# Routed experts on sorted token slots in place of every expert on every token

## What was changed

The shared expert runs once per image as before, but with tokens as rows of its result; it is added to the residual and written to the output. The routed part is sorted: each token's normalised row, its 8 expert weights and its number are written, once for each of its two experts, to a slot in DRAM by an indirect transfer from GpSimd (24 of them, each waiting for the one before to land). Slot numbers come from counting matmuls and small VectorE steps. Then 16 tiles of 256 slots are worked: the first 256 slots of each expert, and eight more whose expert and first slot are read from a table made at run time; the weights of these eight are loaded again by that number and split in the tail. A tile's slots are loaded, transposed and split, go up and down, are scaled by the slot's weight and added to the output's rows in DRAM by two indirect adding transfers (32 in all, each waiting for the one before to land). The slot array, of 10,512 rows of 1,060 bytes, is filled with spare rows by 41 plain transfers while attention runs. A step per image that transposed the residual for the output is gone. The engines' order of the last stage is that of tail().

```diff
+SLOTS = 256
+REGION = 5 * SLOTS
+SPARE = NE * REGION
+N_ROWS = SPARE + SLOTS + 16
+RW = D + NE + 1
+N_OUT = B * TP + SLOTS
+MORE = 8
+TILES = NE + MORE
+N_FILL = SPARE // SLOTS + 1
+
+N_PIECES = 6 + 1 + NE
+PIECES = [("lat", "v0"), ("o0", "o0"), ("r", "fv"), ("q1", "k1"), ("v1", "o1"), ("eb", "gate")]
...
+                           ("gl", ("gl", b)), ("gate", ("gate", b)), ("cwT", ("cwT", b)), ("rk", ("rk", b)),
+                           *((("scat"), ("scat", b, n)) for n in range(2 * NC))):
+            yield at + AT[name] + (AT["SCAT_STEP"] * step[2] if name == "scat" else 0), step
+        at = AT["SH"] + b * AT["SH_STEP"]
+        yield at, ("sa", b)
+        yield at + 0.1, ("sb", b)
+        yield at + AT["SH_STEP"] + 0.2, ("sd", b)
+    yield AT["tot"], ("tot",)
+    yield AT["tr"], ("tr0",)
...
         yield step
-    for b in range(B):
-        for e in range(NE + 1):
-            yield ("expert", b, e)
-            if b == 0 and e + 4 <= NE:
-                yield ("split", 10 + e)
-
-
-
-V_STEPS = {"tok", "xt", "lat", "p1", "mT", "pv", "wo", "fk", "kv", "v1", "kvm", "z", "o", "wo1", "gate", "cwT"}
-A_STEPS = {"q", "k", "v", "p2", "xf", "r", "q1", "k1", "qe", "ke", "kT", "xx", "gl"}
+
+
+def tail():
+
+    for t in range(TILES):
+        yield ("tile", t)
+        if t < 3:
+            yield ("split", 12 + t)
+        elif t - 3 < MORE:
+            yield ("refill", t - 3)
+
+
+
+V_STEPS = {"tok", "xt", "lat", "p1", "mT", "pv", "wo", "fk", "kv", "v1", "kvm", "z", "o", "wo1", "gate", "cwT",
...
+        def load_slots(t):
+            if t >= 2:
+                sp.wait_ge(meta_ok, t - 1)
+                if t > 2:
+                    sp.wait_ge(tr_full, t - 2)
+            if t < NE:
+                src = slots[REGION * t:REGION * t + SLOTS]
+            else:
+                at = sp.value_load(tab[0:1, 1, t - NE:t - NE + 1], min_val=0, max_val=SPARE)
+                src = slots[bass.ds(at, SLOTS)]
+            sp.dma_start(xs[:, t % 2].rearrange("p h w -> p (h w)"),
+                         src.rearrange("(p h) w -> p (h w)", h=2)).then_inc(s_xs[t % 2], 16)
+
         def move_max(i):
             sp.wait_ge(v_free, FREE_NO["mT", i] + 1)
             for part in range(2):
...
+            elif kind == "fill":
+                n = step[1]
+                sp.dma_start(slots[SLOTS * n:SLOTS * n + SLOTS], spare).then_inc(s_rows, 16)
+            elif kind == "split":
+                load_piece(loaded)
+                loaded += 1
+            elif kind == "sd":
+                b = step[1]
+                sp.wait_ge(v_free, FREE_NO[step] + 1)
+                sp.dma_start(out[TP * b:TP * b + TP].rearrange("(t p) d -> p t d", p=TC), X[:, b]).then_inc(s_base[b], 16)
+            elif kind == "tr0":
+                sp.wait_ge(s_scat, 16 * B * 2 * NC)
+                sp.wait_ge(s_base[0], 16)
+                sp.wait_ge(s_base[1], 16)
+                for t in range(2):
+                    load_slots(t)
+        for step in tail():
...
-                def down(b, e):
-
-                    n = (NE + 1) * b + e
-                    wh, wl = We[e]
...
-                    pe.wait_ge(h_ok, n + 1)
-                    for m in range(2):
-                        for c in range(2):
-                            a = 4 * D + D * c + 128 * m
-                            ins = exact(ACC[:, m, 0:TP], wh[:, a:a + 128], wl[:, a:a + 128],
-                                        ehh[:, n % 2, c], ehl[:, n % 2, c], False, e == NE and c == 1)
-                    ins.then_inc(down_done, 1)
...
-                for up, full, free, at in ((UP_A, ma_full, ma_free, 0), (UP_B, mb_full, mb_free, D)):
-                    if n:
-                        pe.wait_ge(free, n)
-                    for m in range(2):
-                        for c in range(2):
-                            a = 2 * D * c + at + 128 * m
-                            ins = exact(up[:, m, 0:TP], wh[:, a:a + 128], wl[:, a:a + 128],
-                                        XMh[:, b, c], XMl[:, b, c], c == 0, c == 1)
-                    ins.then_inc(full, 1)
-                if e:
-                    nc_ = NE * b + e - 1
-                    if nc_:
-                        pe.wait_ge(mc_free, nc_)
-                    a = W_COLS["sel"][0] - W_COLS["eb"][0] + 128 * (e - 1)
...
+            elif kind == "sd":
+                b = step[1]
+                pe.wait_ge(v_free, FREE_NO["cwT", b] + 1)
+                pe.wait_ge(h_ok, b + 1)
+                u = unit(step)
+                wh, wl = We[0]
+                bias_h, bias_l = w("eb", 0)
+                for t in range(NC):
+                    dst = flat(u)[0:TC, D * t:D * t + D]
+                    pe.matmul(dst, cwx[:, b, tok(t)], bias_h, start=True, stop=False)
+                    pe.matmul(dst, cwx[:, b, tok(t)], bias_l, start=False, stop=False)
+                    for c in range(2):
+                        a = 4 * D + D * c
+                        ins = exact(dst, ehh[:, b % 2, c, tok(t)], ehl[:, b % 2, c, tok(t)], wh[:, a:a + D], wl[:, a:a + D],
+                                    False, c == 1)
...
+        def down(t):
+
+            n = B + t
+            wh, wl = We[1 + t % NE]
+            pe.wait_ge(h_ok, n + 1)
+            if t:
+                pe.wait_ge(y_ok, t)
+            else:
+                finished(0, n_big - 1)
+            for h in range(2):
+                for c in range(2):
+                    a = 4 * D + D * c
+                    part = slice(128 * h, 128 * h + 128)
+                    ins = exact(ACC[:, h, 0:D], ehh[:, n % 2, c, part], ehl[:, n % 2, c, part], wh[:, a:a + D], wl[:, a:a + D],
+                                c == 0, c == 1)
+            ins.then_inc(down_done, 1)
+
...
+            t = step[1]
+            wh, wl = We[1 + t % NE]
+            if t < NE:
+                pe.wait_ge(w_lo, len(PIECES) + t + 2)
+            else:
+                pe.wait_ge(more_lo, t - NE + 1)
+            if t:
+                pe.wait_ge(tr_lo, t)
+                pe.wait_ge(ma_free, t)
+            else:
+                pe.wait_ge(v_free, FREE_NO["tr0",] + 1)
+                finished(0, n_big - 3)
+            up(UP_A, 0, wh, wl, XSh[:, t % 2], XSl[:, t % 2], SLOTS).then_inc(ma_full, 1)
+            if t + 1 < TILES:
+                pe.wait_ge(s_xs[(t + 1) % 2], 16 * ((t + 1) // 2 + 1))
+                if t:
+                    pe.wait_ge(tr_lo, t)
+                else:
+                    for n in range(2):
+                        finished(1, len(RINGS[1]) - 1 - n)
+                slot_major(TR, t + 1).then_inc(tr_full, 1)
+            if t:
+                pe.wait_ge(mb_free, t)
+            else:
+                finished(0, n_big - 2)
+            up(UP_B, D, wh, wl, XSh[:, t % 2], XSl[:, t % 2], SLOTS).then_inc(mb_full, 1)
+            if t:
+                down(t - 1)
...
+        def weigh(t):
+
+            act.wait_ge(down_done, t + 1)
+            act.wait_ge(meta_ok, t + 1)
+            if t < 2:
+                for b in range(2, B):
+                    act.wait_ge(s_base[b], 16)
+            else:
+                act.wait_ge(s_add, 32 * (t - 1))
+            for h in range(2):
+                ins = act.activation(Y[:, t % 2, h], ACC[:, h, 0:D], ACT.Identity, scale=cws[:, t % 4, h:h + 1])
+            ins.then_inc(y_ok, 1)
...
+            elif kind == "tile":
+                t = step[1]
+                n = B + t
+                act.wait_ge(ma_full, t + 1)
+                act.wait_ge(h_ok, n - 1)
+                if t < NE:
+                    act.wait_ge(w_hi, len(PIECES) + t + 2)
+                else:
+                    act.wait_ge(more_hi, t - NE + 1)
+                for m in range(2):
+                    ins = act.activation(es[:, n % 2, m, 0:SLOTS], UP_A[:, m, 0:SLOTS], ACT.Silu,
+                                         bias=bcol[:, 1 + t % NE, m:m + 1])
                 ins.then_inc(ma_free, 1)
+                if t + 1 < TILES:
+                    act.wait_ge(tr_full, t + 1)
+                    if t:
+                        act.wait_ge(mb_full, t)
+                    act.activation(XSh[:, (t + 1) % 2], TR[:, :, 0:SLOTS], ACT.Copy).then_inc(tr_hi, 1)
+                if t:
+                    weigh(t - 1)
+                if t == TILES - 1:
+                    weigh(t)
+            elif kind == "refill":
+                i = step[1]
+                p = N_PIECES + i
+                _, hi, _, _ = piece(p)
+                act.wait_ge(s_stage[p % 2], 16 * (p // 2 + 1))
+                act.wait_ge(down_done, i + 1)
+                act.activation(bcol[:, 1 + i], stage[:, p % 2, EXPERT:XW], ACT.Copy)
+                act.activation(hi, stage[:, p % 2, 0:EXPERT], ACT.Copy).then_inc(more_hi, 1)
...
+            elif kind == "scat":
+                _, b, n = step
+                at, done = NC * (n % 2) + n // 2, SCAT_NO[step]
+                if n == 0:
+                    pool.wait_ge(idx_ok, b + 1)
```

(206 more changed lines are left out.)

266 lines of the change are left out of this document (174 added, 92 removed).

## The program it belongs to

```python
hs = jnp.einsum('bsd,ndf->nbsf', x, sw1) + sb1[:, None, None, :]
shared_out = jnp.einsum('nbsf,nfd->bsd', _swiglu(hs), sw2) + sb2.sum(0)
probs = jax.nn.softmax(x @ gate_w + gate_b, axis=-1)
topk_probs, topk_idx = jax.lax.top_k(probs, TOP_K)
cw = jnp.sum(jax.nn.one_hot(topk_idx, N_EXPERTS, dtype=x.dtype) * topk_probs[..., None], axis=2)
hr = jnp.einsum('bsd,edf->ebsf', x, rw1) + rb1[:, None, None, :]
out_e = jnp.einsum('ebsf,efd->ebsd', _swiglu(hr), rw2) + rb2[:, None, None, :]
routed_out = jnp.einsum('ebsd,bse->bsd', out_e, cw)
return shared_out + routed_out
```

## Baseline

| what | value |
|---|---|
| median of 3 runs | 581.5 us (581.36 to 581.88) |
| profiled execution, its own time | 580.13 us |
| profiled execution, span of the trace | 578.3 us |
| TensorE matmul busy | 465.0 us (80%) |
| VectorE busy | 334.8 us (58%) |
| ScalarE busy | 231.0 us (40%) |
| GpSimd busy | 138.9 us (24%) |
| chain that ended last, TensorE | 43% of the span |
| chain that ended last, VectorE | 14% of the span |
| lines 536, 537, 538 (the three matmuls of a full-precision product) in that chain | 13%, 12%, 12% |
| data moved by DMA | 25.78 MB, 45 GB/s in the mean |

### Its profile

How to read it: one execution, slowest core, us unless ns; L and a number is a source line. 1 busy time by engine, 2 the same in 40 slices (tenths; PEclk the granted TensorE clock), 3 DMA queues, 4 the chain that set the end, 5 groups by cost and what they waited for, 6 DMA issues and landing times.

```text
span 578.3 us, 8469 instructions
## 1 busy us (share of the span) xinstructions
PE 465.0 (80%) x3252; PEld 387.8 (67%) x3252; DVE 334.8 (58%) x669; ACT 231.0 (40%) x453; POOL 138.9 (24%) x221
## 2 busy tenths in 40 slices
PE   4376488888988989687499998353899999999996
PEld 3255365465555547365499877342889999999996
DVE  5732756646565573635443645756596566556664
ACT  0322246564364464665467665331441111121111
POOL 9721502122125211312420341311570000000000
PEclk9767579788598568686799988665999999999999
DMA  8336312241231410000100011101130000000000
GB/s 223 95 101 121 91 39 82 50 93 39 58 58 45 97 55 2 1 0 2 34 22 2 1 59 52 52 4 54 56 110 1 19 2 1 18 1 2 20 1 19
DMA packets 11101, 25.78 MB, mean 45 GB/s; under 512 B 1338, under 2 KB 8026, under 8 KB 10282
## 3 DMA queue, kind: packets, MB, share of 16 engines
q1 hardware_dynamic: 11060, 25.23, 16.9%
HBM read 19.73 MB, written 5.28 MB: 43 GB/s over the span
## 4 chain that ended last, share of the span: by engine, by line
PE 43%; DVE 14%; ACT 4%; issue 3%; POOL 0%; DVEq 0%; ACTq 0%
PE unit L536 13%; PE unit L538 12%; PE unit L537 12%; DVE st L1129 2%; DVE ehh L1137 1%; PE unit L739 1%; PE unit L563 1%; ACT xn L870 1%; DVE xm L1254 1%; DVE ehl L1138 1%; DVE X L1242 1%; DVE gq L1349 1%; DVE gt L1351 1%; DVE X L1288 1%; DVE sig L1285 1%
## 5 line engine op out<-in xcount | busy, mean ns | idle before, releaser
L1211 DVE TENSOR_REDUCE mx<-unit 86x2 f32<-86x514 f32 x96 | 63.7, 686 | 34.6 <-PE unit L632 34.0
L1027 ACT ACTIVATE es<-unit,cst 128x258 f32<-128x258 f32 x72 | 30.3, 473 | 121.2 <-PE unit L538 121.1
L536 PE MATMUL unit<-XMh,We 128*128 128x258 f32 x256 | 72.5, 283 | 0.7 <-ACT es L1027 0.7
L537 PE MATMUL unit<-XMl,We 128*128 128x258 f32 x256 | 72.2, 282 | 0.0
L538 PE MATMUL unit<-XMh,We 128*128 128x258 f32 x256 | 72.1, 282 | 0.0
L955 ACT ACTIVATE P<-unit 86x516 f32<-86x516 f32 x96 | 55.0, 588 | 31.1 <-PE unit L649 31.0
L632 PE MATMUL unit<-Kst,Qst 128*86 128x258 f32 x192 | 53.6, 379 | 12.3 <-DVE mx L1211 4.9
L649 PE MATMUL unit<-Qst,Kst 128*86 128x258 f32 x192 | 51.1, 359 | 12.6 <-DVE mx L1211 8.7
L632 PEld LDWEIGHTS unit<-Kst,Qst 128*86 128x86 f32 x192 | 30.0, 200 | 40.3 <-ACT P L955 14.6
L1370 DVE SCALAR_TENSOR_TENSOR eg<-unit,cst,es 128x258 f32<-128x258 f32 x64 | 28.1, 481 | 47.8 <-PE unit L538 47.4
L536 PEld LDWEIGHTS unit<-XMh,We 128*128 128x128 f32 x256 | 48.2, 188 | 0.9 <-issue 0.9
(11 more groups left out here) (237 smaller groups left out, 1174.3 us busy)
## 6 DMA issues: line engine op xcount, KB each, us to landing
stage<-experts SPq DMA_DIRECT2D x9, 768.0 KB, 4.2
qk_scratch<-qh SPq DMA_DIRECT2D x8, 258.0 KB, 2.7
qk_scratch<-ql SPq DMA_DIRECT2D x8, 258.0 KB, 2.7
Qst<-qk_scratch SPq DMA_DIRECT2D x8, 258.0 KB
Kst<-qk_scratch SPq DMA_DIRECT2D x8, 258.0 KB
stage<-weights SPq DMA_DIRECT2D x3, 512.0 KB, 3.6
xps<-patches SPq DMA_DIRECT2D x4, 338.6 KB, 9.8
Qst<-qk_scratch SPq DMA_DIRECT2D x8, 129.0 KB
```

What stands on the lines that cost most here:

```text
L536: pe.matmul(dst, lh, rh, start=first, stop=False)
L537: pe.matmul(dst, lh, rl, start=False, stop=False)
L1027: ins = act.activation(es[:, n % 2, m], UP_A[:, m, 0:TP], ACT.Silu, bias=cst[:, a:a + 1])
L1211: dve.tensor_reduce(mx[:, i % 2, n // 4, a:a + 2], u[0:TC, :, 0:T], AX, ALU.max).then_inc(v_free, 1)
```

## Forecast, written ahead of the run

TensorE bounds the last stage before, a chain of serial transfers after: 437 + 6 + 16 x 6.8 + 3 = 555 us of span, and 2 to 3 us more of time, so 557 us, between 528 and 610 us.

## Timing with the edit

New time over old: 1.158, so slower.

The changed kernel took 673.14 us (median of 4 runs, 672.95 to 675.72) against 581.69 us: a ratio of 1.158, with a 95% interval of 1.154 to 1.161. It was forecast at 557 us, faster, and is slower by 91 us. The profiled execution spans 671.1 us.

What follows compares the result with a forecast made beforehand.

Steps and rivals of the forecast that it cites:

- TensorE's work falls by some 60 us: Last stage: shared steps fill TensorE gaps and 16 tiles take about 77 us, so TensorE's work falls by some 60 us.
- a tile's compute takes 5 to 6 us: Routed tiles: compute alone, TensorE about 4.8 us and VectorE 3.8 us plus 2 us if refilled, gives 5 to 6 us.
- serial transfers take TensorE's place as the limit: Last stage after the change: a chain of serial transfers, two adds per tile at 6 to 7 us, exceeds compute.
- The first adds: Start of the routed tiles: first tile starts near 437 us, loading and transposing included, then 6 us of work.
- the scatters of three images run under the layer before: Scatters before the tiles: the first three images' are hidden; the last six add about 20 us after the last gate.
- Four tiles were forecast at 6.8 us each: Routed tiles: all 16 were priced at 6.8 us each, by two adds in series per tile.
- The price of one add: Adding transfers to the output: an indirect transfer with its wait was taken as 3 to 3.5 us.
- The way to the other side: Scatters and tiles: indirect transfers take 4.5 us, 24 scatters from about 357 us end at 465, tiles 9, end near 620.

## Review

### Why the prediction was wrong

The main cause: the routed part became one chain of indirect transfers that land one at a time, with queues whose order kept the next tile's data from being fetched ahead, and with large loads that made the landings longer. It takes 297 us from the first scatter at 373.8 us to the end at 671.1 us, while TensorE is busy 87 of the 179 us between the first add and the last. With the splits of weights moved ahead of the tiles, the scatters issued without waiting for each landing, and the two adds of a tile in flight together, and no less work, the kernel took 609.46 us instead of 673.14 us: 64 of the 91 us lost were waiting, for landings or behind another step of the same queue. With the weights' second loads left out as well, so that later tiles used other experts' weights, it took 584.52 us (572.27 to 586.21), 25 us less again, about the time of the kernel before (582.6 us beside it).

- That TensorE's work falls by some 60 us, and that a tile's compute takes 5 to 6 us, was right as a count (492 matmuls fewer, 59 us at 0.119 us each). It did not matter: from 440 to 460 us TensorE ran nothing, and from 500 to 520 us one tile.

- That serial transfers take TensorE's place as the limit was right too. The forecast still put the span at 555 us; it was 671 us, 116 us more, in three parts that add up.

- The first adds were forecast for 443 us (first tile at 437 us and 6 us of work) and came at 485.6 us: 43 us. The step that failed was that the scatters of three images run under the layer before, so that the last six add about 20 us. When the last indices were ready at 424 us, 11 scatters were still to be issued, not 6, and the last landed at 468.9 us, 44.5 us later: 24 of the 43 us. The chain of scatters had started only at 373.8 us, 11 us after its first indices, since GpSimd waited 18.3 us for ScalarE at a normalising step that stands ahead of it; splits of weights, 3.4 to 3.5 us each, stood between scatters on GpSimd; and scatters that land in 2.4 us alone took 5.2 to 6.1 us beside the stores of 86 partitions. With the scatters let go together the first slot load came 33 us earlier and the kernel took 652.33 us; with the stores alone cut into 80 and 6 partitions it took 661.42 us. The other 18 us lie before the last indices and behind the last scatter; the forecast gave neither the time of the last gate nor that of the load, so their shares stay open. The trace shows 16.7 us from the first slots' load to the first add (468.9 to 485.6 us): the first tile's products up end at 479.4 us, but its products down stand behind the second tile's products up and start at 482.9 us.

- Four tiles were forecast at 6.8 us each and took 73.6 us (from the add at 485.59 to that at 559.19 us) instead of 27 us: 46 us, the largest part. The step that failed here is a missing one: every tile was priced by its two adds, and no term stood for a tile that waits for its slots. SyncE and GpSimd work in order, the next slot load stood behind a weight load, that load waited for a split on GpSimd, and the split stood behind the adds: three round trips of 21 us and one tile of 10.4 us. With the splits alone moved ahead the round trips were gone and the kernel took 649.48 us.

- The next eleven tiles took 101.6 us (559.19 to 660.79 us), 9.2 us each instead of 6.8 us: 27 us. The price of one add was mis-sized: 3.6 to 3.8 us to land, and 3.9 to 4.5 us from add to add even where nothing else moves, where 3 to 3.5 us was assumed. The last four of these tiles, with no load beside them, took 8.4 us each, so some 17 of the 27 us are the add's own price (an estimate, 11 x 1.6 us) and the rest comes with the loads: beside a 774 KB load a landing took 6.6 us. With only the two adds of a tile put in flight together the kernel took 643.59 us.

- The way to the other side that the forecast named, transfers of 4.5 us and an end near 620 us, came close in two of its terms: scatters ending at 465 us (468.9 measured) and tiles of 9 us (9.2 measured). The first of these was luck, since it took 24 scatters of 4.5 us from 357 us, and they took 4.0 us each from 373.8 us. It too left out the round trips.

### What to carry to other kernels

Sorting work to save matmuls trades an engine that streams for transfers that wait: before making such a change, count the transfers that must land in series, multiply by landing plus issue, and lay that beside the matmuls saved (here 24 scatters of 2.7 us and 32 adds of 4.2 us, some 199 us even with nothing beside them, against 60 us of TensorE). Walk each in-order queue by itself and ask what stands in front of the load that the next tile needs. And price a chained transfer with the bulk transfers beside it, not alone.

### What the runs showed of the hardware that was not expected

The adding transfers landed later than the plain scatters: 3.6 to 3.8 us against 2.4 us when nothing else moves, and their issue kept GpSimd for 1.55 us against 0.92 us. They are also larger (128 rows of 1,024 bytes against 96 rows of 1,060 bytes), and no run tells the adding from the size.

Issues of an indirect transfer that met a VectorE subtraction took longer. In the changed kernel with the splits of weights ahead, the scatters in flight together and the two adds of a tile in flight together, in order of time:

```profile
513.74 1.76 DVE L1716 TENSOR_TENSOR We<-stage,We 128x1536 fp32r<-128x1536 f32 x1 [1.87 <-ACT We L1248]
513.90 3.02 POOL L1351 DMA_INDIRECT tower_out<-Y,idb  x1 [0.30 <-issue]
```

The issue that takes 1.55 us elsewhere takes 3.02 us when it starts during VectorE's subtraction of two SBUF operands, eight times in this trace, each time 0.15 to 0.17 us into the subtraction. Two issues that started 0.06 and 0.13 us before a subtraction, in the kernel without the second loads, took 1.55 us. No run leaves out the subtraction alone, so that it is the cause is not shown by a change. The Trainium skill, "SBUF — State Buffer", section "SBUF: two separate sides", describes a port pair that VectorE and GpSimd lock against each other, also for a VectorE operation with two SBUF inputs against a GpSimd operation that reads SBUF; the 1.47 us agrees with the 1.6 us that the subtraction still had to run.

The four stores of 258 KB over 86 partitions were issued from 423.7 us on; until about 450 us all transfers together moved 43 to 71 GB/s, and the scatters beside the stores took 5.2 to 6.1 us to land instead of 2.4 us. Cut into 80 and 6 partitions, the same bytes let the scatters follow each other every 2.7 to 3.2 us, and the whole kernel took 12 us less.
